# A graph network kernel on one core: diagonals built ahead of the tails, destination rows from a running copy, and the final dense stage beside the joining stage

**Profiler page.** One profiled execution on the slowest core, in us unless ns is written; L12 is line 12 of the kernel. 1 busy time (PEld: TensorE's weight loads), 2 busy tenths in 40 slices (PEclk: granted clock), 3 DMA queues, 4 the chain that ended last, 5 costly groups with the idle time before them and its releaser, 6 DMA issues. The chain is left out here.

```text
span 6218.8 us, 90693 instructions
## 1 busy us (share of the span) xinstructions
PE 4080.5 (66%) x22724; PEld 3107.2 (50%) x22724; DVE 2954.3 (48%) x9962; ACT 2219.7 (36%) x4947; POOL 2267.7 (36%) x2356
## 2 busy tenths in 40 slices
PE   4158778788777777786015555878568888896332
PEld 1035455566666555554015542656556666675332
DVE  1035555554555676765555542322343444445554
ACT  3135565543455555554004443222002333342000
POOL 3757677200443322301730001777000333202777
PEclk9999899999899888898556666676667888897555
DMA  1023566554444444433422235222344433345442
GB/s 43 2 68 90 138 164 166 150 134 122 110 119 106 118 121 113 122 88 94 114 68 62 67 85 145 78 80 77 101 116 118 123 114 113 109 140 115 69 72 55
DMA packets 1007874, 635.89 MB, mean 102 GB/s; under 512 B 861796, under 2 KB 947091, under 8 KB 1007625
## 3 DMA queue, kind: packets, MB, share of 16 engines
q1 hardware_dynamic: 932488, 539.64, 31.6%
q0 software_dynamic: 75264, 95.01, 7.5%
HBM read 315.91 MB, written 320.33 MB: 102 GB/s over the span
## 5 line engine op out<-in xcount | busy, mean ns | idle before, releaser
L330 POOL DMA_INDIRECT ringG<-T,stg x980 | 944.4, 964 | 3046.4 <-DVE stg L339 2753.0
L466 PE MATMUL ps<-Wd,ringG 128*96 128x128 f32 x1960 | 438.1, 343 | 688.8 <-issue 248.6
L466 PEld LDWEIGHTS ps<-Wd,ringG 128*96 128x96 f32 x1960 | 337.8, 213 | 757.9 <-issue 748.7
L369 DVE TENSOR_TENSOR_SCAN zT<-keepT,zT,ps 96x512 f32<-96x512 f32 x343 | 436.1, 1271 | 432.2 <-PE ps L466 216.1
L515 ACT ACTIVATE sdv<-mv,epsc 128x4 f32<-128x4 f32 x196 | 58.3, 297 | 939.3 <-DVE mv L405 938.6
L1658 PE MATMUL ps<-AN,wh 97*125 97x128 f32 (+1 forms) x2016 | 386.1, 272 | 0.0
L1657 PE MATMUL ps<-cent,w 96*125 96x128 f32 (+1 forms) x2016 | 386.0, 272 | 0.0
L1695 DVE TENSOR_REDUCE dss<-wq 125x4 f32<-125x384 f32 (+1 forms) x252 | 139.3, 553 | 517.1 <-ACT wq L1678 517.1
L1436 PE MATMUL ps<-cent,wx 96*125 96x128 f32 x1600 | 338.7, 295 | 37.7 <-DVE wh L1506 37.1
L1515 DVE TENSOR_TENSOR wq<-wq,wc 125x384 f32<-125x384 f32 x200 | 104.0, 557 | 487.2 <-ACT wq L1481 486.8
L1201 POOL DMA_INDIRECT ringG<-TN,stg x196 | 191.5, 977 | 387.8 <-DVE stg L339 311.7
(11 more groups left out here) (347 smaller groups left out, 10035.4 us busy)
## 6 DMA issues: line engine op xcount, KB each, us to landing
ringS<-T SPq DMA_DIRECT2D x294, 192.0 KB
T<-ringO SPq DMA_DIRECT2D x245, 192.0 KB, 2.2
wx<-in_xT SPq DMA_DIRECT2D x200, 187.5 KB, 5.5
T<-wc SPq DMA_DIRECT2D x200, 187.5 KB
T<-wq SPq DMA_DIRECT2D x200, 187.5 KB
X2T<-w SPq DMA_DIRECT2D x200, 187.5 KB
w<-X2T SPq DMA_DIRECT2D x200, 187.5 KB, 2.4
out_x<-wc SPq DMA_DIRECT2D x200, 187.5 KB
```

The source lines that it names most:

```text
L330: pool.indirect_dma_start(ring[:, j, t, :], None, table, bass.IndirectOffsetOnAxis(ap=stg[:, k, TG * j + t:TG * j + t + 1], axis=0)).then_ ...
L369: dve.tensor_tensor_scan(zT[0:D, b], keepT[0:D, ds(g * GW, GW)], ps[0:D, ZB + b], last, ALU.mult, ALU.add).then_inc(S("z"), 1)
L466: ins = pe.matmul(o, ringG[:, j, t], Wd[:, b, t], start=True, stop=not p["own"])
```

**Old kernel.**

- median of 3 runs: 6216.61 us (6210.91 to 6233.72)
- profiled execution, its own time: 6220.6 us
- its span in the trace: 6218.8 us, mean granted TensorE clock 0.81
- PE busy: 4080.5 us (66%)
- DVE busy: 2954.3 us (48%)
- ACT busy: 2219.7 us (36%)
- POOL busy: 2267.7 us (36%)
- DMA: 635.89 MB, mean 102 GB/s

**Computes.**

```python
x = ln(x + gcn3(x))                 # three GCN convolutions (conv1, conv2, conv3)
x = ln(x + tanh(attention(x)))      # "att" and "gat"
node = mlp(x, W_node)               # statistics over all nodes: "mlp"
edge = mlp(edge_attr, W_edge)
msg  = mlp(concat([x[src], x[dst], edge]), W_msg)   # "msg"
x = ln(x + node + seg(msg, dst))    # "join" for the destinations, dense stages for the others
n1 = seg(x[src], dst) / max(deg, 1)   # "hop1"
n2 = seg(n1[src], dst) / max(deg, 1)  # "hop2"
x = ln(x + 0.5 * n1 + 0.5 * n2)
```

**Modification.**

1. Orders: in every convolution, `build_W` of group j + 2 is placed right behind the scan of group j on VectorE, and `diag` of group j + 2 ahead of the tail of group j on ScalarE. Before, both stood at the end of the group.
2. Destinations: the msg stage no longer gathers the destinations' rows. The tail of gat multiplies the scale by `isrep`, so that only the one representative row of a destination is other than zero; mlp goes through the groups backwards and replaces its copy out of PSUM by a scan that carries the representative's row along the slots of its destination. What it stores in `NDT` is then the destination's row of each slot, already turned, and msg loads it from there with plain DMAs, three groups ahead. The transposes of `ringS` and ScalarE's copy of them are dropped. The loops of mlp on SyncE and VectorE are unrolled.
3. Stages: source3 goes ahead of join, join uses other buffers, and two blocks of `final` are woven into each turn of join. So `final` has 14 blocks in join, 28 in hop1 as before, and 8 alone.

```diff
@@ ln_scale
             dve.wait_ge(S("rc"), at(p, "rc", g + 1))
+            if p["tail"] == "tanh":
+                dve.tensor_tensor(sdv[:, b], sdv[:, b], isrep[:, ds(g * TG, TG)], ALU.mult).then_inc(S("u"), 1)
+                dve.wait_ge(S("u"), at(p, "u", g + 1))
@@ conv_dve
                     scan_group(p, i, j)
+                    if j + 2 < NJ:
+                        build_W(p, i, j + 2, p["w"])
                     if p.get("gather") and j == HALF:
                         stage_after(p, i, 0)
                     if ln and j:
                         ln_sum(p, i, j - 1)
                     if ln and j > 1:
                         ln_scale(p, i, j - 2)
-                    if j + 2 < NJ:
-                        build_W(p, i, j + 2, p["w"])
@@ conv_act
+                    if p["own"] and j + 2 < NJ:
+                        diag(i, j + 2)
                     tail(i, j)
                     if ln and j:
                         root(i, j - 1)
-                    if p["own"] and j + 2 < NJ:
-                        diag(i, j + 2)
...
+        def down(i, j):
+            return (NI - 1 - i) * NJ + NJ - 1 - j
@@ mlp_sp
+            def load_rows(i, j):
+                sp.dma_start(ringS[:, j], table_rows(T[4], down(i, j))).then_inc(S(f"s{j}"), 16)
...
-                    sp.dma_start(NDT[i * NJ + j], ndt(j % NB)).then_inc(S(f"o{j}"), 16)
+                    sp.dma_start(NDT[down(i, j)], ndt(j % NB)).then_inc(S(f"o{j}"), 16)
@@ mlp_dve
-            with dve.Fori(0, NI) as i:
+            link(dve, "dve", dve.memset(ndt((NJ - 1) % NB)[:, 0], 0.0))
+            for i in range(NI):
...
-                    dve.tensor_copy(ndt(j % NB)[:, 0], ps[0:D, DB + j % 2, 0:GW]).then_inc(S("y"), 1)
+                    dve.wait_ge(S("y"), at(p, "y", g))
+                    after = ndt((j - 1) % NB if j else (NJ - 1) % NB)[:, 0, 0:1]
+                    dve.tensor_tensor_scan(ndt(j % NB)[:, 0, ::-1], keepT[0:D, ds(down(i, j) * GW + 1, GW)][:, ::-1],
+                                           ps[0:D, DB + j % 2, 0:GW][:, ::-1], after,
+                                           ALU.mult, ALU.add).then_inc(S("y"), 1)
@@ msg_sp
+            def load_ends(i, j):
+                sp.dma_start(xdT_of(j), NDT[i * NJ + j][:, 0]).then_inc(S(f"s{j}"), 16)
             for j in range(NJ):
                 load(0, j)
+                if j < 3:
+                    load_ends(0, j)
...
+                    sp.wait_ge(S("cv"), at(p, "cv", g + 1))
+                    sp.nop(nofuse=True)
+                    if j + 3 < NJ:
+                        load_ends(i, j + 3)
+                    elif not last:
+                        load_ends(i + 1, j + 3 - NJ)
@@ msg_pe, turned
-                pe.wait_ge(S(f"g{j}"), at(p, f"g{j}", (i + 1) * (16 * TG * 2)))
+                pe.wait_ge(S(f"g{j}"), at(p, f"g{j}", (i + 1) * (16 * TG)))
...
-                for t in range(TG):
-                    pe.transpose(ps[0:D, DB + 1, t * P:(t + 1) * P], ringS[:, j, t], ident[:])
@@ msg_pe, message
+                pe.wait_ge(S(f"s{j}"), at(p, f"s{j}", (i + 1) * 16))
...
-                    pe.matmul(o, xdT[:, e], WM[:, 1], start=False, stop=False)
+                    pe.matmul(o, xdT_of(j)[:, e], WM[:, 1], start=False, stop=False)
@@ msg_act, evict
-                act.activation(xdT, ps[0:D, DB + 1, 0:GW], ACT.Copy)
@@ join_sp (join_pe and join_dve in the same way)
-                for j in range(NJ):
+                def group(j):
                     if j + 1 < NJ:
                         load(i, j + 1)
                     if j:
                         store(i, j - 1)
+                load(i, 0)
+                spread(p["beside"], i, p["dense_sp"], group)
@@ passes
-        add_pass("join", "cv y st mv sq rc out", slots=(0, 1, 1, 1, 1), kind="join", tail="copy")
+        add_pass("join", "cv y st mv sq rc out", slots=(0, 1, 1, 1, 1), kind="join", tail="copy",
+                 beside=beside("final", 0, 2))
         add_pass("hop1", "S seg z cv out", NJ, GS, slots=(TG, 0, 0, 0, 1), kind="conv", gather=(gi_i,),
-                 table=T[5], w=wE, W=W["I"], tail="plain", out=TN, beside=beside("final", 0, 4))
+                 table=T[5], w=wE, W=W["I"], tail="plain", out=TN, beside=beside("final", 2 * NI, 4))
@@ TensorE (the other engines in the same way)
-            join_pe(PQ["join"])
-            barrier(pe, "pe")
             end_pe(DQ["source3"])
             barrier(pe, "pe")
             dense_pe_start(DQ["final"])
+            join_pe(PQ["join"])
+            barrier(pe, "pe")
             conv_pe(PQ["hop1"])
-            end_pe(DQ["final"], 4 * NI)
+            end_pe(DQ["final"], 6 * NI)
```

More of the change, by code:

```diff
@@ L121, in build @@
         gx_i = sb("gx_i", [P, ET + TI], I32)
-        gr_i = sb("gr_i", [P, ET + TI], I32)
         gn_i = sb("gn_i", [P, ET + TI], I32)
@@ L143, in build @@
         keep_b = sb("keep_b", [P, 2, P], U8)
-        keepT = sb("keepT", [P, EP], U8)
+        keepT = sb("keepT", [P, EP + 8], U8)
         ringG = sb("ringG", [P, NJ, TG, D])
@@ L157, in build @@
         acc = sb("acc", [P, 2, TG, D])
-        wx = sb("wx", [D, STURN])
+        wx = sb("wx", [P, STURN])
         wh = sb("wh", [D + 1, STURN])
@@ L163, in build @@
         wq = sb("wq", [P, STURN])
-        w1 = sb("w1", [D + 1, STURN])
+        w1 = sb("w1", [P, STURN])
         w2 = sb("w2", [D + 1, STURN])
@@ L876, in load_mask_row @@
                 sp.dma_start(x2_rows(j, slice(D, D + 1)),
-                             LINE[2:3].rearrange("r (g e) -> g r e", e=GW)[i * NJ + j]).then_inc(S(f"m{j}"), 16)
+                             LINE[2:3].rearrange("r (g e) -> g r e", e=GW)[down(i, j)]).then_inc(S(f"m{j}"), 16)
             for j in range(NJ):
-                load_group(dict(p, m=None), sp, 0, j)
+                load_rows(0, j)
             def turn(i, last):
@@ L888, in turn @@
                     sp.nop(nofuse=True)
-                    sp.dma_start(NDT[i * NJ + j], ndt(j % NB)).then_inc(S(f"o{j}"), 16)
+                    sp.dma_start(NDT[down(i, j)], ndt(j % NB)).then_inc(S(f"o{j}"), 16)
                     if not last:
[L891 to L894, removed]
+                        load_rows(i + 1, j)
+            for i in range(NI):
+                turn(i, i == NI - 1)
             for j in range(NJ):
@@ L993, in emlp_act, with xdT_of @@
                                           accum_out=stE[:, 1, ds(g, 1)]).then_inc(S("out"), 1)
-        xdT, heT = wc[0:D, GW:2 * GW], wc[0:D + 2, 2 * GW:3 * GW]
+        heT = wc[0:D + 2, 2 * GW:3 * GW]
+        def xdT_of(j):
+            return w1[0:D, j % 4 * GW:(j % 4 + 1) * GW]
         def xsT_of(j):
@@ L1135, in join_buf @@
         def join_buf(b):
-            return (wc, wq)[b][0:D, 0:3 * GW].rearrange("p (k e) -> p k e", k=3)
+            return (wx, w1)[b][0:D, 0:3 * GW].rearrange("p (k e) -> p k e", k=3)
         def join_sp(p):
@@ L1146, in load @@
                 sp.dma_start(join_buf(j % 2)[:, 2], AGG[g]).then_inc(S(f"r{j}"), 16)
-                sp.dma_start((wc, wq)[j % 2][D:D + 2, 2 * GW:3 * GW],
+                sp.dma_start((wx, w1)[j % 2][D:D + 2, 2 * GW:3 * GW],
                              LINE[0:2].rearrange("r (g e) -> g r e", e=GW)[g]).then_inc(S(f"s{j}"), 16)
@@ L1155, in join_sp @@
             with sp.Fori(0, NI) as i:
-                load(i, 0)
-                for j in range(NJ):
+                def group(j):
                     if j + 1 < NJ:
@@ L1178, in join_pe, with group @@
                         pe.matmul(o, join_buf(j % 2)[:, 1, e], AN[0:D], start=False, stop=False)
-                        ins = pe.matmul(o, (wc, wq)[j % 2][0:D + 2, 2 * GW + t * P:2 * GW + (t + 1) * P], AM[:],
+                        ins = pe.matmul(o, (wx, w1)[j % 2][0:D + 2, 2 * GW + t * P:2 * GW + (t + 1) * P], AM[:],
                                         start=False, stop=True)
                     ins.then_inc(S("cv"), 1)
+                spread(p["beside"], i, p["dense_pe"], group)
         def join_dve(p):
             with nc.vector.Fori(0, NI) as i:
-                for j in range(NJ):
+                def group(j):
                     ln_sum(p, i, j)
@@ L1188, in join_dve @@
                         ln_scale(p, i, j - 1)
+                spread(p["beside"], i, p["dense_dve"], group)
                 ln_scale(p, i, NJ - 1)
@@ L1761, in build @@
         add_pass("att", "y out", 0, GS, slots=(TG, 0, 1, 0, 1), kind="att", gather=(gx_i,), s=T[3])
-        add_pass("gat", ln_sig + "D th", NJ, slots=(0, 1, 1, 0, 1), kind="conv", m=GX, s=T[3], own=True,
+        add_pass("gat", ln_sig + "D th u", NJ, slots=(0, 1, 1, 0, 1), kind="conv", m=GX, s=T[3], own=True,
                  w=wE, W=W["G"], tail="tanh", out=T[4])
         add_pass("mlp", "seg y cv th out", slots=(0, 1, 1, 0, 1), kind="mlp", s=T[4])
-        add_pass("msg", "D seg z cv y th u sq out", NJ, GS, slots=(2 * TG, 1, 0, 1, 1), kind="msg",
-                 gather=(gx_i, gr_i), ngather=2)
```

(33 more changed lines are left out.)

**Effect.** The edit saved 5.9% of the run time.

The changed kernel took 5850.94 us (median of 4, 5838.9 to 5880.05) against 6220.89 us (6210.91 to 6233.72) for the kernel before on the same chip: ratio 0.9411, 95% interval 0.9371 to 0.9451. The forecast was 5940 us, so the direction held and the gain was a third larger: 370 us, not 275.

A forecast was written before the change was run, and what follows sets the result against it. Stages follow one another behind barriers, so their gains add: gat 90 + other convolutions 35 + msg 110 - mlp 10 + join 50 = 275 us, giving 5940 us, between 5850 and 6030.

The forecast's parts named there:

- Gat, forecast 90 us: In gat, diagonals built first end 200 us of TensorE's waits; scan and VectorE's layer norm take part back: 90 us gained.
- The other convolutions, forecast 35 us: Same orders in the other convolutions, TensorE mostly filled by dense work: about 35 us gained together, little of it in hop2.
- Msg, forecast 110 us: In msg, gather wait 79.1 us, TensorE's work 60 us and ScalarE's copy 30 us go, overlapping in part: 110 us gained.
- Mlp, forecast 10 us lost: In mlp, the scan is longer than its copy and passes a value from group to group: 10 us lost.
- Join, forecast 50 us: 14 final blocks moved into join save 152 us; turns of 62 us instead of 48 take 100 us back: 50 net.

**Why the direction was right and the gain larger than forecast.**

The forecast was a gain of 275 us with 5940 us, between 5850 and 6030; measured were 5850.94 us, at the edge of that range, a gain of 370 us. The main cause of the measured outcome is that two things went off the path: ScalarE's diagonals, which stood behind the tail (the step that turns a group's product into its output rows), and the second gather of the stage msg. Putting ScalarE's diagonals back behind the tail, alone, costs 187 us of the gain (6037.5 us); putting the second gather back, alone and with its rows unused, costs 153 us (6003.7 us) of it. Weaving blocks of the dense stage final into the stage join is worth only 26 to 45 us. These add up to about the whole.

- **Gat, forecast 90 us, measured 160.** The forecast let TensorE's waits for ScalarE's and VectorE's diagonals go, 152.0 and 47.9 us, and took more than half of them back for the scan and the layer norm on VectorE. That the first goes was right: 16.6 us stayed. The second stayed whole, 47.4 us, and a wait of 41.6 us for the scan came. Together the waits fell by 94 us, near the 90 of the forecast, which is in part luck, as one part went otherwise than said. The step that failed is that TensorE's own time was taken to stay as it was. What was not counted is the clock. With the waits of 4.9 us gone from between the products, the granted clock of the stage rose from 0.66 to 0.77, and TensorE's same 1,176 products took 173.7 us of busy time instead of 237.2. With ScalarE's diagonals put back alone the clock was 0.69 and they took 216.3 us. The forecast also gave VectorE's order a part; with that order alone put back the kernel took 5847.7 us, no more than with it. The 47.9 us that TensorE waited for VectorE's diagonals were 5 waits of up to 9.6 us and stayed: they are not what an order inside the groups moves.
- **Why ScalarE's order mattered so much in gat.** Before the change every group ran 1.28 us table load, 0.49 us tanh, 1.28 us table load, 0.30 us root and 1.26 us of diagonals in a row between two groups' products of TensorE. The table loads are 84 of 1,283 ns in the stage, 108 us in all, before and after; the diagonals just no longer stand behind them. The Trainium skill, "ScalarE: Activation LUTs", section "What ACT_TABLE_LOAD costs", states about 1,283 ns for a load whatever the set, and this trace has the same. Its larger figure for a whole switch, about 2.66 us with a drain, is not what these rows show, where tanh starts 1.29 us after the start of its load.
- **The other convolutions, forecast 35 us, measured 25.5.** Conv1 gave nothing, conv2 and conv3 gave 30.0 us and hop2 lost 4.5. The gain hangs on ScalarE's order: with that put back the stretch was 46 us longer, with VectorE's alone put back 4 us shorter. Hop2 has no diagonals from ScalarE; with VectorE's old order it took 525.7 us, with the new one 533.9.
- **Msg, forecast 110 us, measured 157.** The gain was put together from TensorE's wait for the gather, 79.1 us, an estimated 60 us of TensorE's work and 30 us of ScalarE's copy, less an overlap. Both the size and the parts were wrong. The step that failed is taking TensorE's wait as the price of the gather, with GpSimd's busy time, 375 of 515 us, named as something that halves but not as what bounds the stage. Between two gathers lie 0.3 us of issue, and with them the 392 gathers fill 496 of 526 us, so the stage could be no shorter than GpSimd's list. With TensorE's transposes and ScalarE's copy put back alone the kernel took 5846.9 us: with one gather, that work was free. TensorE did 1,878 instructions in 304 us at a clock of 0.88 where it needs 308 us for 1,677 at 0.79. Conversely, the 410 us that TensorE was busy before the change were a sign of a low clock and not of much work: with the second gather and the short work its busy time was 420 us, at 0.60.
- **What a gather's row is.** The Trainium skill, "Perfetto Trace Analysis", section "DMA Instruction — SWDGE (GPSIMD)", says that such a row ends when the descriptors are written and not when the data has moved. No run here shows what the end of a row stands for. In msg before the change a gather started every 1.25 us while the DMA engines were busy 0.27 of the time; that the limit lies in GpSimd's issuing, and not in the transfers, is argued from these two numbers and was not tried apart.
- **Mlp, forecast 10 us lost, measured 2.5 gained.** The scan takes 1.28 us where the copy took 0.69, 49 times, and the stage did not get longer. TensorE still waits 50.9 us for the mask rows' loads in it, 50.0 us before. The loops of the stage were unrolled in the same change; whether that paid for a part of the scan was not tried.
- **Join, forecast 50 us, measured 23.** The 14 blocks left the stretch where they cost 10.9 us each, 152 us, and came back in join, whose loads and stores now span 469 us and not 342. The forecast named the mechanism, SyncE's list holding back join's loads; the step that failed is its size, 62 us for a turn that took 67 us (469 / 7), seven times over. Join without the weaving took 344 us as before, so source3's new place did not speed it up. Nor is the waiting new: TensorE waited 131.2 us for join's loads before the change, 143.1 us without the weaving and 135.5 us with it, so the blocks' work hardly filled those waits. With join's loads issued ahead of the block's transfers the kernel took 5782.4 us, TensorE's wait for loads in join fell from 135.5 to 77.7 us and the stretch from source3 to hop2 from 1281.3 to 1212.4 us. The loads then stand ahead of join's own stores too, and the two effects were not separated.

**What to carry to other kernels.**

An engine whose list runs without a gap bounds its stage even if its busy share reads 73%: add the fixed gap between its instructions to their time before you call the rest spare, and compare that sum with the stage, not the wait of the engine behind it. In a list in program order, put what the neighbour needs next ahead of what waits for the neighbour; look for the loop (product, table load, tail, diagonals, product), and price its opening by the whole loop. When two stages are woven together, place the loads of the one ahead of the other's transfers, and ahead of stores that wait, in the shared issuing list; here that was worth 61 us, more than the weaving itself.

**What the runs showed that was not expected.**

A stage's granted clock is the mean over stretches at two levels, 1.2 GHz and 2.4 GHz; in gat a pair of products took 0.63 us in the rows of before, behind an idle time of 4.91 us, and 0.38 us in the changed kernel, behind one of 0.91 us. Two such pairs, before and then changed:

```profile
3408.71 0.63 PE L466 MATMUL ps<-Wd,ringG 128*96 128x128 f32 x2
3402.21 0.38 PE L468 MATMUL ps<-Wd,ringG 128*96 128x128 f32 x2
```

In msg the same products had a granted clock of 0.60 with two gathers, 0.79 with one, and 0.88 when 196 transposes were added, and the stage lasted 522, 369 and 364 us. Mean durations of one product lay at 426, 352 and 322 ns. In gat the waits that went, 94 us, brought 64 us of busy time back on top. Busy time of TensorE in a stage with gaps is therefore no lower bound for it. What activity lifts the clock was not tried apart.
